# Sorted rows of a two-of-eight mixture: fixed room per expert, and ranks and indirect writes block by block

## The diff under test

Each expert gets 1024 rows in `sorted_u` of a half, so that a row's place is 1024 times its expert plus its rank, whatever the other experts hold. Ranks and places are then made for each block of 512 rows (four blocks, `j` = 0 to 3; blocks 0 and 1 make the first half), by `do_totals`, `do_rank`, `copy_totals` and `place_rows`. The 16 writes of a half become four runs of four: those of the first half stand after GpSimd's steps 16, 17 (two runs) and 18, those of the second half behind its last step, two of them with a wait for tile 5 and tile 14 of the first half. The tiles' experts and their rows in `sorted_u` (`ROW`) come from `sort_tiles`, still once per half; SyncE reads a register for each tile and loads each tile with a DMA of its own, where a DMA loaded up to four. The places in `sorted_y`, which stays packed, are worked out later by `place_outputs`. `sorted_u` grows from 1.47 MB to 4.19 MB per half; it is zeroed by ScalarE's queue in eight DMAs in steps 4 to 11, from a tile that GpSimd clears in step 2, where SyncE's queue zeroed it in two DMAs behind the loads of the inputs. VectorE's `weigh` moves from the end of a step to near its start.

```diff
+BG = GROUPS // 2
+CAP = HB * T
...
-        SLOT = sb("SLOT", [P, 2, GROUPS], U32)
+        SLOT_U = sb("SLOT_U", [P, 2, GROUPS], U32)
+        SLOT_Y = sb("SLOT_Y", [P, 2, GROUPS], U32)
+        ROW = sb("ROW", [P, 2, NTL], U32)
-        sorted_u = [nc.dram_tensor(f"sorted_u{k}", (NTL * P, D), F32).ap() for k in range(2)]
+        sorted_u = [nc.dram_tensor(f"sorted_u{k}", (E * CAP, D), F32).ap() for k in range(2)]
...
+        def of_block(j):
+
+            return slice((j % 2) * BG * E, (j % 2) * BG * E + BG * E)
+
+        def of_half_a(u):
+
+            return block_of(u) is not None and block_of(u)[1] < NBLK // 2
...
-            sp.wait_ge(zero_set, 1)
-            for half in range(2):
-                sp.dma_start(sorted_u[half].rearrange("(i p) d -> p i d", p=P),
-                             Yg[:, 0:1, :].broadcast_to([P, NTL, D])).then_inc(zeroed, 16)
...
-                sp.dma_start(XT[:, k, 0:n, :],
-                             sorted_u[half][i * P:(i + n) * P, :].rearrange("(j p) d -> p j d", p=P)).then_inc(x_in[k], 16)
+                for j in range(n):
+                    r = sp.value_load(ROW[0:1, half, i + j:i + j + 1], min_val=0, max_val=E * CAP - P)
+                    sp.dma_start(XT[:, k, j, :], sorted_u[half][bass.ds(r, P), :]).then_inc(x_in[k], 16)
...
-                if a and LAYERS[a[0]] == "ffn" and a[1] == NB - 1:
-                    do_rank(a[0] // 2, 0, 1)
+                if of_half_a(gone):
+                    do_totals(*block_of(gone))
...
+                if of_half_a(gone):
+                    do_rank(*block_of(gone))
...
+            def do_totals(ph, j):
+
+                need(pe, gated, ph, j)
+                ring_r.take(pe, ("totals", ph, j))
+                mm(dve_bank("totals", ph, j)[of_block(j), 0:P], OH[:, j * BT:j * BT + BT].rearrange("p n k e -> p (n k e)"),
+                   ones, start=True, stop=True).then_inc(ranked.sem, 1)
+                ring_r.give(("totals", ph, j), placed, ph, j, 1)
+
+            def do_rank(ph, j):
+
+
+                need(pe, placed, ph, j, 1)
+                ring_r.take(pe, ("rank", ph, j))
+                bank, n = dve_bank("rank", ph, j), BG * E
+                known = slice(0, n * (j % 2 + 1))
+                if j % 2:
+                    mm(bank[:, n:n + E], totals[:], of_expert, start=True, stop=True)
+                mm(bank[:, 0:n], below, OH[:, j * BT:j * BT + BT].rearrange("p n k e -> p (n k e)"), start=True, stop=False)
+                mm(bank[:, 0:n], totals[known, :], earlier_groups[known, of_block(j)], start=False,
+                   stop=True).then_inc(ranked.sem, 1)
+                if j % 2:
+                    ring_r.give(("rank", ph, j), sorted_, ph, j // 2, 1)
                 else:
-                    need(pe, sorted_, ph, half, 1)
-                    ring_r.take(pe, ("rank", ph, half))
-                    bank = dve_bank("rank", ph, half)
-                    mm(bank[:, P:P + E], totals[:], of_expert, start=True, stop=True)
-                    mm(bank[:, 0:P], below, own, start=True, stop=False)
-                    mm(bank[:, 0:P], totals[:], earlier_groups, start=False, stop=True).then_inc(ranked.sem, 1)
-                    ring_r.give(("rank", ph, half), sorted_, ph, half, 7)
+                    ring_r.give(("rank", ph, j), placed, ph, j, 2)
...
+                if i == 0:
+                    do_rank(ph, 2)
                 if i == 9:
-                    do_rank(ph, 1, 0)
+                    do_totals(ph, 3)
                 if i == 10:
-                    do_rank(ph, 1, 1)
+                    do_rank(ph, 3)
                 if i in (12, 16):
...
                 do_b2(ph, 1)
+                do_totals(ph, 2)
                 do_wo(layer, NB - 1)
...
+            ZN = CAP * E * D // P // 4
+
+            def zero(half, x):
+
+                act.wait_ge(zero_set, 1)
+                act.dma_start(sorted_u[half].rearrange("(p i) d -> p (i d)", p=P)[:, x * ZN:x * ZN + ZN],
+                              G[:].rearrange("p n c r -> p (n c r)")[:, 0:ZN]).then_inc(zeroed, 16)
+
             for ph in range(2):
                 for s in own_steps(ph):
+                    if ph == 0 and 4 <= s < 12:
+                        zero((s - 4) // 4, s % 4)
...
+                if block_of(gone) is not None:
+                    weigh(*block_of(gone))
...
-                    sort_rows(a[0] // 2, 0)
+                    sort_tiles(a[0] // 2, 0)
...
+                if of_half_a(gone):
+                    copy_totals(*block_of(gone))
...
+                if of_half_a(gone):
+                    place_rows(*block_of(gone))
...
+            def copy_totals(ph, j):
+                need(dve, ranked, ph, j, 1)
+                v.tensor_copy(totals[of_block(j), :], dve_bank("totals", ph, j)[of_block(j), 0:P]).then_inc(placed.sem, 1)
+
+            def one_hot(first, n):
+
+                return OH[:, first // 2:(first + n) // 2].rearrange("p n k e -> p (n k) e")
+
+            def place_rows(ph, j):
+
+                half, at = j // 2, (j % 2) * BG
+                io = iota[:].unsqueeze(1).broadcast_to([P, BG, E])
+                need(dve, ranked, ph, j)
+                v.scalar_tensor_tensor(rank[:], io, float(CAP), dve_bank("rank", ph, j)[:, 0:BG * E].rearrange(
+                    "p (g e) -> p g e", e=E), ALU.mult, ALU.add).then_inc(placed.sem, 1)
+                need(dve, placed, ph, j, 2)
+                tt(rank[:], rank[:], one_hot(j * BG, BG), ALU.mult).then_inc(placed.sem, 1)
+                need(dve, placed, ph, j, 3)
+                v.tensor_reduce(place[:, at:at + BG], rank[:], AX.X, ALU.add).then_inc(placed.sem, 1)
+                need(dve, placed, ph, j, 4)
+                if ph:
+                    dve.wait_ge(scattered[half], 16 * GROUPS)
+                v.tensor_copy(SLOT_U[:, half, at:at + BG], place[:, at:at + BG]).then_inc(placed.sem, 1)
+                if j % 2:
+                    v.tensor_scalar(ntiles[:, 0], dve_bank("rank", ph, j)[:, BG * E:BG * E + E], 1.0 / P,
+                                    (P - 1) / (2.0 * P), ALU.mult, ALU.add).then_inc(sorted_.sem, 1)
+
+            def sort_tiles(ph, half):
 
                 def done(x):
                     need(dve, sorted_, ph, half, x)
 
                 if ph:
                     need(dve, mixed, ph - 1, HB * half + HB - 1)
+                done(1)
+                v.tensor_scalar(ntiles[:, 1], ntiles[:, 0], ROUND, ROUND, ALU.add, ALU.subtract).then_inc(sorted_.sem, 1)
                 done(2)
+                tt(upto_n[:], ntiles[:, 1].unsqueeze(1).broadcast_to([P, E, E]), upto, ALU.mult).then_inc(sorted_.sem, 1)
+                v.tensor_scalar(spare[:], ntiles[:, 1], -float(P), float(CAP), ALU.mult, ALU.add).then_inc(sorted_.sem, 1)
                 done(3)
                 v.tensor_reduce(last[:], upto_n[:], AX.X, ALU.add).then_inc(sorted_.sem, 1)
                 done(5)
+                tt(past[:], tile_no.unsqueeze(2).broadcast_to([P, NTL, E]),
+                   last[:].unsqueeze(1).broadcast_to([P, NTL, E]), ALU.is_ge).then_inc(sorted_.sem, 1)
                 tt(first[:], last[:], ntiles[:, 1], ALU.subtract).then_inc(sorted_.sem, 1)
                 done(6)
+                v.tensor_reduce(npast[:], past[:], AX.X, ALU.add).then_inc(sorted_.sem, 1)
+                tt(skip[:], past[:], spare[:].unsqueeze(1).broadcast_to([P, NTL, E]), ALU.mult).then_inc(sorted_.sem, 1)
                 done(8)
+                v.tensor_scalar(EID[:, half], npast[:], float(E - 1), None, ALU.min).then_inc(sorted_.sem, 1)
                 done(9)
+                v.tensor_reduce(row[:, 0], skip[:], AX.X, ALU.add).then_inc(sorted_.sem, 1)
                 done(11)
+                v.scalar_tensor_tensor(row[:, 1], tile_no, float(P), row[:, 0], ALU.mult, ALU.add).then_inc(sorted_.sem, 1)
                 done(12)
+                v.tensor_scalar(ROW[:, half], row[:, 1], float(E * CAP - P), None, ALU.min).then_inc(sorted_.sem, 1)
+
+            def place_outputs(ph, half):
+
+                def done(x):
+                    need(dve, sorted_, ph, half, TILES_READY + x)
+
+                done(-6)
+                v.scalar_tensor_tensor(move[:], iota[:], -float(CAP // P), first[:], ALU.mult, ALU.add).then_inc(sorted_.sem, 1)
+                done(1)
+                v.scalar_tensor_tensor(skip[:, 0:GROUPS], move[:].unsqueeze(1).broadcast_to([P, GROUPS, E]), float(P),
+                                       one_hot(half * GROUPS, GROUPS), ALU.mult, ALU.mult).then_inc(sorted_.sem, 1)
+                done(2)
+                v.tensor_reduce(moved[:, 0], skip[:, 0:GROUPS], AX.X, ALU.add).then_inc(sorted_.sem, 1)
+                done(3)
+                tt(moved[:, 1], moved[:, 0], place[:], ALU.add).then_inc(sorted_.sem, 1)
+                done(4)
+                v.tensor_copy(SLOT_Y[:, half], moved[:, 1]).then_inc(sorted_.sem, 1)
...
+                if i == 0:
+                    place_rows(ph, 2)
                 if i == 9:
```

(97 more changed lines are left out.)

18 lines of the change are left out of this document (removed).

## What the kernel has to compute

```python
def moe_ff(x, w_gate, w1, b1, w2, b2):          # x: 8 x 256 x 128, 8 experts, hidden width 512
    t = x.reshape(B * T, D)
    probs = jax.nn.softmax(t @ w_gate, axis=-1)
    tw, ti = lax.top_k(probs, 2)
    tw = tw / jnp.sum(tw, axis=-1, keepdims=True)
    out = jnp.zeros_like(t)
    for e in range(N_EXPERTS):
        we = jnp.sum(jnp.where(ti == e, tw, 0.0), axis=-1)
        h = jax.nn.gelu(t @ w1[e] + b1[e]) @ w2[e] + b2[e]
        out = out + we[:, None] * h
    return out.reshape(B, T, D)

h = x + attention(layer_norm(x, ln1_w, ln1_b), w_qkv, b_qkv, w_o, b_o)
return h + moe_ff(layer_norm(h, ln2_w, ln2_b), w_gate, w1, b1, w2, b2)
```

## The kernel as it stood

| what | value |
|---|---|
| median of 3 runs | 859.33 us (859.17 to 860.81) |
| profiled execution: its own time / span of the core | 862.53 us / 860.7 us |
| mean granted TensorE clock | 0.946 |
| busy TensorE, matmul | 747.8 us (87%) |
| busy VectorE | 544.2 us (63%) |
| busy ScalarE | 542.2 us (63%) |
| busy GpSimd | 482.6 us (56%) |

### One profiled run, no edit

The page is one execution under the profiler, slowest core; times in us unless marked ns, Lnnn a source line. Parts: engine busy times, 40 slices in busy tenths (PEclk is TensorE's granted clock), DMA queues, the critical chain, the costliest instruction groups (busy, mean ns, idle before and its releaser), DMA issues.

```text
span 860.7 us, 21301 instructions
## 1 busy us (share of the span) xinstructions
PE 747.8 (87%) x7166; PEld 536.6 (62%) x7166; DVE 544.2 (63%) x1370; ACT 542.2 (63%) x1264; POOL 482.6 (56%) x906
## 2 busy tenths in 40 slices
PE   1999999999999949977988999999999994898960
PEld 1765665665665539977964555566666553897960
DVE  4689998878898712312486888787888871231232
ACT  0277776887777727634546666778777771764630
POOL 5658678766773460525655665736677447042436
PEclk9999898999999969998999999999999996998995
DMA  9400000000000235656310000000000023565732
GB/s 268 133 3 2 3 2 2 3 3 2 3 3 3 82 104 157 186 176 176 87 40 14 17 15 9 2 3 3 3 3 3 3 68 119 146 189 165 230 114 70
DMA packets 57657, 56.29 MB, mean 65 GB/s; under 512 B 6856, under 2 KB 42448, under 8 KB 57552
## 3 DMA queue, kind: packets, MB, share of 16 engines
q1 hardware_dynamic: 39200, 39.13, 15.9%
q0 software_dynamic: 4096, 8.40, 3.3%
q10 hardware_dynamic: 14256, 7.41, 3.0%
HBM read 40.10 MB, written 14.29 MB: 63 GB/s over the span
## 4 chain that ended last, share of the span: by engine, by line
PE 46%; DVE 22%; POOL 16%; issue 8%; DMA 5%; ACT 2%; POOLq 0%; ACTq 0%; DVEq 0%
DVE M L1109 12%; PE bankO L466 9%; PE bankE L485 7%; POOL sorted_u L1560 7%; PE bankE L707 6%; PE bankE L439 6%; PE bankR L720 5%; POOL Yg L1578 3%; DVE QKV L1071 3%; PE bankR L452 2%; PE bankE L476 2%; DMA Yg<-sorted_y,SLOT 2%; PE bankE L695 2%; PE bankR L506 1%; DMA XT<-sorted_u 1%
## 5 line engine op out<-in xcount | busy, mean ns | idle before, releaser
L1109 DVE TENSOR_REDUCE M<-bankR 128x2 f32<-128x512 f32 x512 | 326.6, 684 | 64.3 <-PE bankR L452 62.5
L834 ACT ACTIVATE Pr<-bankE 128x512 f32<-128x512 f32 x512 | 277.4, 595 | 108.9 <-PE bankE L439 106.4
L452 PE MATMUL bankR<-KQ 32*128 32x256 f32 x1024 | 171.2, 339 | 5.1 <-DVE M L1109 3.0
L466 PE MATMUL bankO<-Pr,Vx 128*32 128x256 f32 x2048 | 166.9, 398 | 0.6 <-ACT OT L828 0.6
L439 PEld LDWEIGHTS bankE<-KQ 32*128 32x128 f32 x1024 | 78.7, 187 | 95.8 <-issue 62.3
L1312 DVE COPY Yb<-bankR 128x128 f32<-128x128 f32 x92 | 26.4, 290 | 167.9 <-PE bankR L720 166.1
L439 PE MATMUL bankE<-KQ 32*128 32x256 f32 x1024 | 132.0, 333 | 0.0
L452 PEld LDWEIGHTS bankR<-KQ 32*128 32x128 f32 x1024 | 110.0, 191 | 17.1 <-DVE M L1109 12.7
L951 ACT ACTIVATE G<-bankE,W 128x128 f32<-128x128 f32 x368 | 101.1, 383 | 19.6 <-PE bankE L707 18.6
L1560 POOL DMA_INDIRECT sorted_u<-U,SLOT x64 | 62.0, 969 | 85.2 <-DVE past L1292 66.9
L707 PE MATMUL bankE<-XTT,W 128*128 128x128 f32 x736 | 103.4, 288 | 3.9 <-ACT G L951 1.8
(11 more groups left out here) (169 smaller groups left out, 1154.0 us busy)
## 6 DMA issues: line engine op xcount, KB each, us to landing
W<-in_w1b SPq DMA_DIRECT2D x92, 258.0 KB, 3.2
sorted_y<-Yb ACTq DMA_DIRECT2D x92, 64.0 KB
XT<-sorted_u SPq DMA_DIRECT2D x20, 256.0 KB
sorted_u<-Yg SPq DMA_DIRECT2D x2, 1472.0 KB, 9.6
KQ<-MT SPq DMA_DIRECT2D x128, 4.0 KB
X<-in_x SPq DMA_DIRECT2D x8, 128.0 KB, 7.5
sorted_u<-U,SLOT POOLq DMA_INDIRECT x64
Yg<-sorted_y,SLOT POOLq DMA_INDIRECT x64, 2.7
```

The lines of the kernel that those rows point to most:

```text
L452: k = mm(dve_bank("raw", layer, b, h)[:, z * T:z * T + T], QT[rows, kb, g, z * P:z * P + P], KT[rows, kb, g, :], start=True, stop=True)
L466: k = mm(bankO[SL * j:SL * j + SL, cols], Vx[:, b % VB, kc, HG * g + j, :], Pr[:, g % 2, j, kc, :], start=(g % 2 == 0 and kc == 0), stop=( ...
L834: nc.scalar.activation(Pr[:, (h // HG) % 2, h % HG], act_bank("S", layer, b, h).rearrange("p (k q) -> p k q", k=TT), ACT.Exp, scale=EXP_SC ...
L1109: v.tensor_reduce(M[:, b % 2, :, h], dve_bank("raw", layer, b, h).rearrange("p (t k) -> p t k", t=TT), AX.X, ALU.max, negate=True).then_in ...
```

## Measured

The edit cost 2.1% of the run time.

The changed kernel took 878.67 us (median of 10 runs, 875.5 to 884.2) against 860.75 us (10 runs): a ratio of 1.0212, 95% interval 1.0177 to 1.0247. It is 2% slower, where 838 us had been forecast.

What follows compares the result with a forecast made beforehand. TensorE was taken to stand still at each half's start until sorted rows were written and read back. From 859 us, 26 us saved, less 6 us in attention and 0 to 2 us, net 21, gave 838 us (829 to 849).

Steps and rivals of the forecast that it cites:

- 26 us saved in front of the four halves: Start of each mixture half: TensorE's wait for sorted rows shrinks, 17.5 us at first halves plus 8.6 at second halves.
- slower loads: Row loads by separate DMAs with registers: with zeroing and the clear in step 2, put at 0 to 2 us.
- Second half: Start of each second half: write runs end around tile 14, so waits of 4.4 and 4.2 us go, 8.6 in all.
- The rival that it named: SyncE's queue: register and DMA per tile cost 0.4 us on 92 tiles, attention loses 6 us; about 876 us, chance 0.04.
- First half: Start of each first half: last early write ends near 300, rows ready at 308; TensorE waits 3.5 us, not 12.2.
- Attention: Full attention steps: each first-half block adds a copy, matmuls and four VectorE operations, about 1.5 us, 6 us for four.
- Zeroing: Zeroing of the sorted-row buffer: with the clear in step 2 and slower loads, put at 0 to 2 us.

## Afterwards

### Why the prediction was wrong

The forecast was 838 us: 26 us saved in front of the four halves, some 6 us of extra work in attention, and 0 to 2 us for zeroing and slower loads. Measured were 878.67 us against 860.75, 1.0212 times the time before (1.0177 to 1.0247).

In the profiled executions, from the start of a block's attention to the third turn of its mixture (a turn is TensorE's transposition of a group of up to four tiles), the two phases took 120.6 and 124.2 us, against 120.7 and 121.6 before: the saving in front of the first halves was eaten up. The start of the second halves, where 8.6 us should have been saved, cost 13.4 us more, and 2.9 us were lost elsewhere.

**The main cause is the way in which the rows are fetched.** Because a tile's rows now lie wherever its expert's room is, SyncE reads a register and issues a DMA for each of 92 tiles, where 24 DMAs with fixed addresses fetched up to four tiles each. One such load takes about 1.1 us of SyncE's queue (268 ns and 152 ns for reading the register, 338 ns for the issue, and gaps), and the experts' weights go through the same queue. With the old loads put back and all else as changed, the kernel took 850.47 us, 28 us less than with the new ones and 0.982 times the time before (0.9754 to 0.9887). That kernel fetches from fixed rows and leaves out the choice of rows: it shows the price of the new loads and cannot be used. Some 17 of the 28 us hang on the registers, 11 on the number of DMAs: with one load a tile and no register, the choice of rows left out again, it took 861.72 us. Of the 29.4 us between the profiled executions with the new and the old loads, 23.9 lie in the start of the second halves.

**Second half, expected to save 4.4 and 4.2 us, and slower loads, put at 0 to 2 us: this is the step that failed.** The prediction let the wait go because the writes end around tile 14. They do: the last lands at 362.8 us, before the first half ends, and with the old loads the stretch from the first half's last turn to the second half's fourth turn falls from 38.6 and 39.1 us to 33.5 and 33.7, even a little more than forecast. With the new loads it rises to 45.4 and 45.7: sixteen loads at 1.1 us hold the queue for 18 us, and TensorE waits 6.6 and 6.4 us for weights behind them, and about 3 us for rows. After these waits its clock is lower, too: the same matmuls of the stretch keep it busy for 35.7 and 36.3 us at a mean granted clock of 0.89, and for 32.0 us at 1.00 with the old loads. The prediction did look at the pace of these loads, but only for the first four of a half, and it had no wait for weights behind them.

**The rival that it named was the right mechanism, with too small a chance.** It said that a register and a DMA for each tile hold SyncE's queue back, 0.4 us on each of 92 tiles, and gave 876 us, for a chance of 0.04. That it nearly met the result is in part luck: it had 37 us for the loads, where putting the old ones back gave 28, and 6 us for attention, where 20.6 were lost. In place it did not meet it. Nothing was lost evenly: within the first half, from the third turn to the last, the tiles took 26.7 us against 26.3. The loss comes as a burst where a half begins. Putting half of the sixteen loads behind four weight loads gave back only 5.0 and 3.1 us of the 12 us in that stretch, and the kernel took 875.81 us: a row load and a weight load together take about 2.2 us of the queue, where TensorE takes 1.8 us for a tile, so nothing is left to catch up with.

**First half, expected to save 8.7 us in each phase: near in size, not in the way.** The prediction had the last early write end near 300 us and no longer decide, and the rows ready at 308 us. But the last run of four writes began only at 299.30 us, behind the run before it and the normalising of the last sequence. Its last write was issued at 303.24 us, and the first row load began when it had landed, at 306.04; with 1.1 us for each load the rows were ready at 311.80 us, 5.0 us earlier than before. From the last attention output to the third turn the time did fall by 7.0 and 11.0 us, but in part only because attention ended later.

**Attention, put at about 1.5 us for each block ranked early, 6 us in all: mis-sized, 20.6 us.** At the full clock, step 15, which ranks a phase's first block, lost 1.95 us: 1.1 us of matmuls, and 0.8 us in which TensorE waited for VectorE's weighting. The prediction had counted the operations added, but TensorE, busy for 15.9 of 16.2 us there, had no room for a wait. At this price four blocks make 7.8 us (an estimate, four times 1.95). Later GpSimd's early writes delay the normalised rows of the next sequence, and TensorE waits 1.6 us for them in each phase; with the first half's ranks and writes put back this wait is gone. Most of the 9.6 us that are left lies with the clock, for which the prediction had no term: the granted clock fell from 1.00 (2.4 GHz) to 0.50 (1.2 GHz) for part of the last steps, briefly in the first phase (a mean of 0.89 in step 17), which lost 7.0 us in all, and longer in the second (means of 0.68 to 0.80), which lost 13.6. That the clock alone can be worth this much is shown by two kernels with the first half's ranks and writes put back, one with the old loads and one with the new, whose TensorE instructions in step 18 are the same: 13.44 us at 1.00, 19.88 us at a mean of 0.61.

What brings the fall is not shown. The Trainium skill, Perfetto Trace Analysis, "Matmul Optimizations", says that the engine scales its power with its use and that matmuls should run back to back. These traces agree only in part: in the changed kernel the clock fell in slices of 2 us in which TensorE was busy for 1.24 and 1.46 us, but it stayed at 1.00 through one with 0.92 us and after it, and in the pair above TensorE was busy for 1.53 and 1.85 us of the two slices before the fall, and for 1.54 and 1.85 us where none came. With counting and ranking moved later in the step, the waits of 0.8 us went and the kernel took 871.76 us, 7 us less, and yet the clock fell in step 18.

**What the early first-half writes were worth is little.** With the old loads, and so with the choice of rows left out, the kernel takes 853.9 us with the first half's ranks and writes where they had been, and 850.47 us with them early: 9.9 and 11.4 us gained in front of the first halves, 11.2 and 8.8 us of it lost again in attention. Most of the clean gain of the change lies in the second half's writes. One of the four executions with the early writes and the old loads took 840.94 us, at a mean granted clock of 0.960 where the other three had 0.931 to 0.945. It lies within the range forecast, 829 to 849 us, and hints that with the clock up the early writes would be worth more; no trace of it shows where.

**Zeroing** by eight DMAs of 1024 KB in steps 4 to 11, where two of 1472 KB had done, shows no cost: the block's first sequence is finished at 207.76 us against 207.99.

### What to carry to other kernels

Count a queue in DMAs and register reads, not in bytes: here a layout that made addresses dynamic also split the transfers, and every load behind them in the same queue paid at the moment the burst came. In a stretch where TensorE has no idle time, ask what a moved operation adds to TensorE and makes it wait for, and price in its clock. Where a wait in front of one stage is shortened by work moved into the stage before, add up both stages: the wait also shrinks when the stage before it merely ends later.

### What the runs showed of the hardware

The time that SyncE took to issue a DMA hardly followed the bytes. The median was 338 ns for one tile of 64 KB and for 258 KB of weights, both with an address from a register; with fixed addresses it was 382 ns for up to 256 KB of four tiles and 432 ns for one tile of 64 KB, with the same 512-byte rows. The two with fixed addresses:

```profile
L384 SPq DMA_DIRECT2D XT<-sorted_u x24: 359/382/503, 313.9 to 805.3; - x24
```

```profile
L400 SPq DMA_DIRECT2D XT<-sorted_u x92: 319/432/542, 309.5 to 809.9; - x92
```

Reading the register cost more than the issue: one load took 0.48 us of the queue with a fixed address, 1.1 us with a register. The Trainium skill, Perfetto Trace Analysis, "DMA Optimizations", says that splitting DMAs may let some start sooner where the DMA engines are mostly idle. Here, with a DMA share of 0.46 in the second half's start, sixteen split loads with registers kept the weights waiting 9.5 us longer than four loads of four tiles (until 382.31 us against 372.86): the issuing queue was the limit and not the DMA engines.

The granted clock fell to 0.50 for some 20 us in one kernel and stayed at 1.00 in another with the same TensorE instructions in that step; four executions of each agreed within 3 us, so it seems to come with the kernel, and the runs do not show by what. Within one kernel it varies as well: ten executions of the changed kernel spread from 875.5 us, at a mean clock of 0.940, to 884.2 us, at 0.915, so one profile shows one of these and not the typical one.
